# Query chunks in half sums and new instruction orders in a gated cross-attention block

### What is the reference?

```python
def _L0_xattn_ref(X, encoder_output, causal_mask, padding_mask, Wq, bq, Wk, bk, Wv, bv, Wo, bo):
    B, LQ, LKV = (4, 256, 256)
    HID, H, G = (512, 32, 8)
    q = X @ Wq.T + bq
    k = encoder_output @ Wk.T + bk
    v = encoder_output @ Wv.T + bv
    ...
    scores = jnp.einsum('bgrqd,bgkd->bgrqk', q, k) / jnp.sqrt(jnp.float32(HD))
    scores = jnp.where(causal_mask[None, None, None, :, :], -jnp.inf, scores)
    scores = jnp.where(padding_mask[:, None, None, None, :], -jnp.inf, scores)
    w = jax.nn.softmax(scores, axis=-1)
    out = jnp.einsum('bgrqk,bgkd->bgrqd', w, v)
    out = out.reshape(b, H, LQ, HD).transpose(0, 2, 1, 3).reshape(b, LQ, HID)
    return out @ Wo.T + bo

def _L0_ffn_ref(x, gate_w, up_w, down_w, gate_scale, up_scale, down_scale):
    gate = jax.nn.silu(_quantized_matmul(x, gate_w, gate_scale))
    up = _quantized_matmul(x, up_w, up_scale)
    fuse = gate * up
    return _quantized_matmul(fuse, down_w, down_scale)

x = x + jnp.tanh(g_xattn[0]) * _L0_xattn_ref(_layernorm(x, axis=-1), ctx_2048, ...)
x = x + jnp.tanh(g_ffn[0]) * _L0_ffn_ref(_layernorm(x, axis=-1), ...)
```

### Which lines change?

A chunk of q is now two pieces in TensorE's order, each with two of the four slices of the contraction (6 matmuls), so that other steps can stand between them. VectorE makes both halves of the low part of the context (`cl`), of which GpSimd made the second before; one semaphore counts both. The orders of TensorE, ScalarE, VectorE and GpSimd are new: the first half of `xl` and the second layer-norm step come ahead of the context's low part, `mxh` starts ahead of the second `spq`, and `mxh`, `warmm` and pieces of q alternate. The amount of real work is the same; TensorE's order has 7 more `warm` matmuls (6 ahead of k, one behind) and one more `warmm`. The step with `fuse_s` stands directly ahead of `kl` in both orders of VectorE.

```diff
@@ -56,23 +56,23 @@
     slab put slab*3 y*4
 """)
 PE_ORDER = order("""
-    warm*14 xT warm*8 xT warm*4 k q spk q spq warm*4 spq mxh*4 warmm*3 q mxh*2 q spq mrow mxh*2 v spq mxh*3 mrow
-    mxh v mxh sc mrow sc mxh sc wt sc mxh*2 wt sc mxg wt mrow wt sc denT wt mxg attT sc mxg mrow out mxg sc mxg
-    mrow wt*2 sc wt sc wt denT sc mxg attT wt sc mxg mrow out mxg wt*2 mrow sc denT sc x2T attT wt sc gu sc wt*2
-    gu wt out denT gu attT gu out gu down x2T gu*7 down*5
+    warm*14 xT warm*9 xT warm*9 k q*2 spk warm q*2 spq warm*4 mxh*2 spq warmm mxh warmm mxh q mxh q*3 spq mrow
+    mxh*2 v mxh v mxh*2 mrow spq warmm mxh warmm mxh sc mxh mrow mxh sc mxh*2 sc*2 mrow wt*2 sc mxg wt*2 sc mxg
+    wt denT sc wt mrow mxg sc attT mxg wt*2 sc mxg mrow out mxg sc denT mxg wt mrow sc attT mxg wt sc out sc mrow
+    wt*2 sc wt denT x2T wt sc gu sc gu wt*2 attT gu denT gu attT out*2 gu*2 x2T down gu*6 down*5
 """)
 ACT_ORDER = order("""
-    ld_ident ld_wk ld_cols warm ch xh wk ch gates wq xh wq kh mask_k qh spk wq qh wv spq_lo wq spq wo*2 qh*2 spq
-    nm spq nm exp nm exp*4 nm un exp ath exp nm exp nm exp un exp*2 ath exp nm un nm exp*2 h2h ath exp th exp fh
-    th un fh th ath fh th*2 fh*2 h2h th*2 fh th fh*2 th*2 fh th fh*2 th fh
+    ld_ident ld_wk ld_cols warm xh wk ch gates xh ch wq*2 kh mask_k qh wv spk wq qh spq_lo wq spq wo*2 qh*2 spq
+    nm*2 spq exp nm exp*2 nm exp*2 un exp*2 nm exp ath un exp nm exp nm exp ath exp*2 nm un exp h2h exp th exp fh
+    th un ath fh th*2 ath fh*2 th*2 h2h fh*2 th*2 fh th fh th fh th fh th fh*2
 """)
 DVE_ORDER = order("""
-    stats1 ln1 stats1 columns cl ln1 xl wk wq xl gates kl ql spk ql spq_hi mx*5 ql mx ql mx*7 v mx*5 atT mx atl
-    mx*7 atT mx*2 atl mx*2 x2 mx*2 stats2 ln2 atT h2l atl ga ff fl ga ff fl atT ga atl ff fl x2 ga stats2 ff ga
-    ln2 fl ff fl h2l ga ff ga ff fl ga ff fl*2 ga ff ga ff fl ga ff fl*2 ga ff y fl y*3
+    stats1 ln1 stats1 xl ln1 columns wk cl xl cl wq gates kl ql spk spq_hi ql mx*5 ql*2 mx*3 v mx*12 atT mx*3 atl
+    mx*5 atT mx*3 atl mx x2 stats2 ln2 atT h2l ga ff fl ga ff atl fl atT ga ff ga atl ff fl*2 x2 stats2 ln2 ga ff
+    ga ff h2l fl*2 ga ff ga fl ff ga ff fl ga fl ff ga ff fl ga ff fl*2 y*4
 """)
 POOL_ORDER = order("""
-    power1*2 cl wql mask_q wql*2 wvl wo xb wo cast*8 power2 cast*4 power2 ya*2
+    power1*2 wql mask_q wql*2 wvl wo xb wo cast*9 power2 cast*3 power2 ya*2
 """)
 CAST_BY = {"Pool": tuple(range(12)), "DVE": (), "ACT": ()}
 DOWN = [(0, range(0, 6), 0), (0, range(6, FT), 0), (1, range(0, 6), 0), (1, range(6, FT), 0), (1, range(0, 6), 1),
@@ -191,7 +191,7 @@
         rstd, normed = ([sem(f"{n}{i}") for i in (1, 2)] for n in ("rstd", "normed"))
 
         xT_ready, x_high, x_low = sem("xT_ready"), sem("x_high"), sem("x_low")
-        c_high, c_low = sem("c_high"), [sem("c_low0"), sem("c_low1")]
+        c_high, c_low = sem("c_high"), sem("c_low")
         k_ready, k_high, k_low = sem("k_ready"), sem("k_high"), sem("k_low")
         q_ready, q_high, q_low = sem("q_ready"), sem("q_high"), sem("q_low")
         v_ready, v_done = sem("v_ready"), sem("v_done")
@@ -305,9 +305,6 @@
                     i = int(name[-1]) - 1
                     pool.wait_ge(vareps[i], n + 1)
                     pool.tensor_tensor(rs[:, i, n:n + 1], ve[:, i, n:n + 1], mhalf[:, :], ALU.pow).then_inc(rstd[i], 1)
-                if name == "cl":
-                    pool.wait_ge(c_high, 2)
-                    pool.tensor_tensor(cl[:, 2:4, :], cin[:, 2:4, :], ch[:, 2:4, :], ALU.subtract).then_inc(c_low[1], 1)
                 if name == "mask_q":
                     pool.wait_ge(ld_masks, 16)
                     pool.tensor_scalar(mask_s[:, :, :].rearrange("p i l -> p (i l)"), masks_u8[:, 0:3 * L], -BIG, 1.0,
@@ -472,8 +469,9 @@
                 if name == "ln1":
                     normalise(0, n, xn, xin)
                 if name == "cl":
-                    dve.wait_ge(c_high, 1)
-                    dve.tensor_tensor(cl[:, 0:2, :], cin[:, 0:2, :], ch[:, 0:2, :], ALU.subtract).then_inc(c_low[0], 1)
+                    half = slice(2 * n, 2 * n + 2)
+                    dve.wait_ge(c_high, n + 1)
+                    dve.tensor_tensor(cl[:, half, :], cin[:, half, :], ch[:, half, :], ALU.subtract).then_inc(c_low, 1)
                 if name == "columns":
                     dve.wait_ge(ld_cols, 16)
                     dve.tensor_scalar(bq_c[:, :], cols[:, C_BQ:C_BK], SQK, None, ALU.mult)
@@ -622,24 +620,26 @@
                     last.then_inc(xT_ready, 1)
                 if name == "k":
                     pe.wait_ge(wk_low, 1)
-                    for i in range(2):
-                        pe.wait_ge(c_low[i], 1)
+                    pe.wait_ge(c_low, 2)
                     for k in range(KT):
                         for s, (w, d) in enumerate(three(wk_h, wk_l, ch, cl)):
                             last = mm(avb[:, 0:L], w[:, k, :], d[:, k, :], start=k == 0 and s == 0,
                                       stop=k == KT - 1 and s == 2)
                     last.then_inc(k_ready, 1)
                 if name == "q":
-                    pe.wait_ge(wq_low[n], 1)
-                    pe.wait_ge(x_low, TT)
-                    if n == 1:
-                        pe.wait_ge(k_low, 1)
-                    past(pe, q_low, n - 1)
-                    for k in range(KT):
+                    m, part = divmod(n, 2)
+                    if part == 0:
+                        pe.wait_ge(wq_low[m], 1)
+                        pe.wait_ge(x_low, TT)
+                        if m == 1:
+                            pe.wait_ge(k_low, 1)
+                        past(pe, q_low, m - 1)
+                    for k in (2 * part, 2 * part + 1):
                         for s, (w, d) in enumerate(three(wq_h, wq_l, xh, xl)):
-                            last = mm(q_banks[n], w[:, n, k, :], d[:, k, :], start=k == 0 and s == 0,
+                            last = mm(q_banks[m], w[:, m, k, :], d[:, k, :], start=k == 0 and s == 0,
                                       stop=k == KT - 1 and s == 2)
-                    last.then_inc(q_ready, 1)
+                    if part == 1:
+                        last.then_inc(q_ready, 1)
                 if name == "v":
                     if n == 0:
                         pe.wait_ge(wv_low, 1)
```

### What does the profiler show before the change?

The page is one execution under the profiler, slowest core; times in us unless marked ns, Lnnn a source line. Parts: engine busy times, 40 slices in busy tenths (PEclk is TensorE's granted clock), DMA queues, the critical chain, the costliest instruction groups (busy, mean ns, idle before and its releaser), DMA issues.

```text
span 110.7 us, 2908 instructions; the slowest of 8 cores (108.5 to 110.7 us)
## 1 busy us (share of the span) xinstructions
PE 96.2 (87%) x1173; PEld 61.8 (56%) x1173; DVE 65.3 (59%) x233; ACT 50.8 (46%) x98; POOL 43.5 (39%) x47
## 2 busy tenths in 40 slices
PE   5993898589979779888899879999999999999980
PEld 2351574146534245434254435796976899994870
DVE  0356978642986255768128973154569747786432
ACT  2307679931543737534547256555333335544000
POOL 4030698999999843214405015068102000000500
PEclk9999999967999999999999999999999999999999
DMA  1999999940009782525460073992000000000121
GB/s 39 198 229 326 325 325 351 317 162 0 3 3 282 242 251 83 184 107 162 145 271 0 1 278 104 295 386 86 3 6 0 0 6 0 0 6 0 47 95 47
DMA packets 4748, 14.85 MB, mean 134 GB/s; under 512 B 640, under 2 KB 1664, under 8 KB 4608
## 3 DMA queue, kind: packets, MB, share of 16 engines
q1 hardware_dynamic: 4304, 14.27, 39.0%
q10 hardware_dynamic: 432, 0.41, 2.0%
HBM read 14.14 MB, written 0.52 MB: 132 GB/s over the span
## 4 chain that ended last, share of the span: by engine, by line
PE 63%; DVE 14%; DMA 10%; ACT 7%; issue 2%; SPq 1%; ACTq 0%; DVEq 0%
PE quad L778 20%; PE mxb L792 9%; DMA cin<-in_ctx_t 7%; DVE junk L524 6%; PE avb L727 5%; PE quad L706 5%; ACT ws L421 4%; DMA qs<-nm 3%; PE quad L713 3%; PE mxb L752 2%; PE quad L752 2%; PE tpb L640 2%; PE mxb L686 2%; PE mxb L678 2%; PE tpb L734 1%
## 5 line engine op out<-in xcount | busy, mean ns | idle before, releaser
L524 DVE CUSTOM_DVE_ANT_0 junk<-mxb,mask_q 128x256 bf16<-128x256 f32 x64 | 23.4, 421 | 11.6 <-PE mxb L678 8.5
L421 ACT ACTIVATE ws<-quad 128x1024 f32<-128x1024 f32 x16 | 16.4, 1023 | 13.8 <-PE quad L713 13.6
L445 ACT ACTIVATE th<-quad,tanh_s 128x128 f32<-128x128 f32 x24 | 7.5, 361 | 11.7 <-PE quad L778 11.7
L778 PE MATMUL quad<-h_h,wg 128*128 128x128 f16 x96 | 12.0, 219 | 0.1
L778 PE MATMUL quad<-h_h,wu 128*128 128x128 f16 x96 | 12.0, 219 | 0.0
L778 PE MATMUL quad<-h_l,wg 128*128 128x128 f16 x96 | 12.0, 219 | 0.0
L778 PE MATMUL quad<-h_l,wu 128*128 128x128 f16 x96 | 12.0, 219 | 0.0
L706 PE MATMUL quad<-mask_k,ident_b 128*128 128x512 bf16 x32 | 9.6, 382 | 2.5 <-DMA qs<-nm 1.4
L612 PE MATMUL mxb<-warm_pe 128*128 128x512 bf16 x30 | 9.4, 469 | 1.3 <-POOL warm_pe L289 1.3
L565 DVE SCALAR_TENSOR_TENSOR ga<-th,quad 128x256 f32<-128x256 f32 x12 | 5.0, 419 | 8.4 <-ACT th L445 8.2
L792 PE MATMUL mxb<-wd,f_h 128*128 128x256 fp8e4 (+1 forms) x36 | 9.8, 308 | 0.0
(11 more groups left out here) (150 smaller groups left out, 202.5 us busy)
## 6 DMA issues: line engine op xcount, KB each, us to landing
st_f<-in_gate_w SPq DMA_DIRECT2D x3, 768.0 KB, 5.6
st_f<-in_up_w SPq DMA_DIRECT2D x3, 768.0 KB, 6.3
st_f<-in_down_w SPq DMA_DIRECT2D x2, 768.0 KB, 5.7
st_wq<-in_Wq_t SPq DMA_DIRECT2D x4, 256.0 KB, 9.2
st_wo<-in_Wo_t SPq DMA_DIRECT2D x1, 1024.0 KB, 12.1
st_wq<-in_gate_w SPq DMA_DIRECT2D x1, 768.0 KB, 6.0
st_wo<-in_up_w SPq DMA_DIRECT2D x1, 768.0 KB, 5.3
st_wq<-in_down_w SPq DMA_DIRECT2D x1, 768.0 KB, 8.2
```

The source lines that it names most:

```text
L421: act.activation(ws[:, n % WS, :, :, :, :].rearrange("p b k j q -> p b (k j q)"), quad[:, score_banks(n), :], ACT.Exp, scale=1.0 / SSC).th ...
L445: last = act.activation(th[:, n % FR, i, :], gu_banks[n][:, P * i:P * (i + 1)], ACT.Tanh, scale=tanh_s[:, f:f + 1])
L524: last = dve.tensor_tensor_reduce(junk[:, n % 4, i, :], mxb[:, b, L * i:L * (i + 1)], mask_q[:, t, :], 1.0, -3.4e38, ALU.add, ALU.max, mx[ ...
L778: last = mm(gu_banks[n][:, at:at + P], w[:, k, tile(f)], d[:, k, tile(t)], start=k == 0 and s == 0, stop=k == KT - 1 and s == 1)
```

### How fast was the old version?

| what | us |
|---|---|
| median of 3 runs | 113.39 |
| lowest and highest run | 112.25 and 115.06 |
| the profiled execution | 112.5 |
| span of its slowest core | 110.7 |
| spans of all cores | 108.5 to 110.7 |
| TensorE (PE) busy | 96.2 |
| VectorE (DVE) busy | 65.3 |
| ScalarE (ACT) busy | 50.8 |
| GpSimd (POOL) busy | 43.5 |

### Faster or slower?

Faster: a run takes 5.4% less time than it did.

| what | before | after |
|---|---|---|
| median, us | 113.62 (4 runs) | 106.94 (4 runs) |
| lowest and highest run, us | 112.25 and 115.06 | 106.78 and 108.39 |
| ratio of the times, 95% interval | | 0.9455 (0.9295 to 0.9615) |
| the profiled execution, us | 112.5 | 106.78 |
| span of its slowest core, us | 110.7 | 104.7 |

The kernel is 5.5% faster; the ratio leaves out the slow run of 108.39 us, in which one core had a granted clock of 0.984. TensorE is not busy for less time; it waits for less. These are the rows of after that answer to those of before.

What follows compares the result with a forecast made beforehand. TensorE was taken to bound the kernel from 69.3 us on, so only an earlier start gains: 1.75 us at the transposed scores, later loss and recovery cancelling, 113.4 - 1.8 = 111.6 us, range 109.6 to 113.3.

Steps and rivals of the forecast that it cites:

- the middle: First transposed scores to feed-forward: longer stall at the fifth step of scores, given back by fewer second-tile waits for maxima.
- what bounds the kernel: TensorE from 69.3 us on, 38.28 us busy of the last 41.7; gains only by letting that part start earlier.
- the late q chunks: Third and fourth q chunk on TensorE: half chunks with scores between keep the clock up; end 2 us earlier, near 25.3.
- The first scores: TensorE after k: no longer behind the second spread and four idle matmuls, so about 0.5 us earlier.
- from the chunks to the first transposed scores: Scores that began at 33.94 should begin near 32.2, a gain of 1.75 us.
- the loss that the prediction named: VectorE still waits about 2 us before the sixth maximum, since all of q stands ahead of it.
- The clock: TensorE, mean 0.88 between 20 and 34 us: half chunks keep it up; falling again with a 2 us DMA wait, 114 us.
- the low part of Wk: Front up to k: should not move; this and the low part of the context still end near 12.9 us.

### Why was the prediction wrong?

The prediction was a gain of 1.8 us, to 111.6 us; the kernel took 106.94 us, below the range of 109.6 to 113.3. The direction and the place of one gain were right, its size was too small, and a second gain of the same order was priced at nothing.

**The main cause.** The time falls by about 6 us for two reasons: in the middle, between the first transposed scores and the feed-forward part, TensorE no longer waits for row maxima and exponentials; and its clock, which before fell on most cores, stays up with the new orders of the front. The time of the kernel is that of its slowest core. The spans of single cores, over all runs of each kernel, part the two reasons:

| kernel | cores with a mean granted clock of at least 0.999 | their spans, median (lowest to highest), us | slowest core of a run, median, us |
|---|---|---|---|
| before (13 runs, beside the experiments) | 24 of 104 | 107.3 (106.4 to 109.0) | 111.3 |
| new orders of the middle alone | 8 of 32 | 104.6 (103.5 to 105.6) | 110.3 |
| new orders of the front alone | 27 of 32 | 106.7 (106.2 to 107.4) | 108.2 |
| the whole change | 29 of 32 | 103.7 (102.6 to 104.9) | 104.9 |

At the full clock the whole change is worth 3.6 us, the middle alone 2.7 and the front alone 0.6. The slowest core gains 6.4 us; the 2.8 us that are left are an estimate of what the clock gives, as the slowest core lay 4.0 us above the full-clock median before and lies 1.2 above it after. In the profiled cores TensorE reaches the first transposed scores 3.2 us earlier (30.73 instead of 33.94 us), and from there to the feed-forward part it takes 32.79 us instead of 35.42, 2.6 us less. With the new orders of the front alone the kernel took 110.24 us (ratio 0.966), and its middle kept the old waits for maxima and exponentials: 1.2, 0.8 and 1.1 us. With the new orders of the middle alone that stretch took 32.7 us instead of 34.9 (medians of the cores), while the front stayed late; the time of that kernel was too scattered to be read.

**Right: what bounds the kernel.** From the first feed-forward matmul to the end it takes 41.18 us, 41.34 before. The whole gain is an earlier start of this part: 63.52 instead of 69.36 us.

**Right in size: the late q chunks.** The prediction had the clock stay up and the fourth chunk end near 25.3 us; the clock was 1.00 between 20 and 34 us, and the chunk ended at 25.03. The first scores, forecast 0.5 us earlier, came 0.9 us earlier, at 19.09; 0.41 us of this is an earlier k. The reason given, that they no longer stand behind the second spread and four idle matmuls, holds for the spread only: the four idle matmuls still run directly ahead of them, from 18.12 us on.

**Wrong, a term of the sum: from the chunks to the first transposed scores.** The prediction let the fourth chunk end at 25.3 instead of 28.2 us, which is 2.9, and called it 2; of this it let 1.75 us arrive at the first transposed scores, because VectorE still waits for the sixth pair of maxima. They came 3.2 us earlier. That wait is there: the sixth pair begins only 2.03 us earlier, at 25.98 instead of 28.01. What the sum left out is that the new order moves one group of raw scores behind the first transposed scores, so that twelve stand ahead of them instead of thirteen; from the sixth pair to the first transposed scores it takes 4.75 us instead of 5.93. With the new orders of the front alone, where thirteen groups stand ahead, the way from the end of the fourth chunk to the first transposed scores took 6.36 us, against 5.64 before; with the whole change it took 5.70. So the loss that the prediction named is there, some 0.7 us, and the moved group gives it back. That 5.64 and 5.70 are so near is a balance of the two.

**Wrong, the step that failed most: the middle.** It was expected to lose something at the fifth transposed scores, which were taken to stand ahead of the sums with the values, and to win that back by fewer waits for maxima in the second tile: zero in all. The middle became 2.6 us shorter on the profiled cores, 3.0 between the medians. The order was misread: in both orders two sums with the values stand ahead of the fifth scores, and it is the fourth scores that now come ahead of both sums. The wait at the fifth scores was 0.55 us, against 0.65 before. And the waits for maxima in the second tile were not made up by a loss: before, TensorE waited 1.2 us inside the raw scores of the second tile and 0.8 us ahead of a transpose of maxima, and 1.1 us more for exponentials. VectorE needs four passes of 0.35 us, 1.4 us, for a group of raw scores of that tile. Before, the eight groups started 1.3 to 7.2 us apart, some with a single step of scores between them; the new order spreads them evenly, 1.7 to 3.0 us apart, and those 3.1 us of waits are gone. They stood in the waits of the profile before, by line and cause, and could have been summed. Which single move removes which wait was not tried. Part of the gain is given back by a new wait for the second layer norm, 0.9 us on the profiled core. GpSimd now casts a ninth weight slab ahead of it; the cast starts when the slab has landed, and the small power step of the layer norm runs behind it:

```profile
58.83 1.47 POOL L339 CAST wd<-st_f 128x1536 fp8e4<-128x1536 f32 x1 [2.29 <-DMA st_f<-in_down_w]
60.26 0.55 POOL L307 TENSOR_TENSOR rs<-ve,mhalf 128x1 f32<-128x1 f32 x1
```

VectorE had the input of that step ready at 58.51 us. The four cores on which this wait is longest, 0.7 to 1.4 us, are the four with the longest spans after the change, 104.0 to 104.7 us; it is the next thing to move.

**The clock: right that it matters, priced too low.** On the profiled core of before the third q chunk ran at the 1.2 GHz level: 12 matmuls took 2.75 us, 1.48 for the fourth at 2.4. From the first scores to the end of the fourth chunk it took 8.31 us there, 6.63 to 6.64 on the three cores whose clock held in that stretch, and 5.94 with the change: of the 2.4 us that are won there, 1.7 are the clock and 0.7 the order. But that core, with a mean clock of 0.985, had lost little. In the 13 runs of before the slowest core had a mean of 0.954 to 0.969 in twelve, and the prediction took its gain off the median time, which such cores set. With the change but whole late chunks the kernel took 107.75 us, and 10 of 32 cores had a mean below 0.99; with the change it was 1 of 32. With only the three idle matmuls of before moved between the scores it was 64 of 88, before 78 of 104, and the time did not change (0.9975). So the halves are one part of what keeps the clock up; which other move of the front keeps it was not tried. In the middle of the profiled cores the clock has no part: it was 1.00 before and after.

**Missed: the low part of Wk.** Before, VectorE took 1.61 us for it, while GpSimd made the second low part of the context. Timeline of the two engines before,

```profile
11.25 1.61 DVE L491 SCALAR_TENSOR_TENSOR wk_l<-st_wk,wk_h 128x512 f16<-128x512 f32 x1
```

```profile
11.15 1.16 POOL L310 TENSOR_TENSOR cl<-cin,ch 128x512 f16<-128x512 f32 x1 [2.85 <-ACT ch L373]
```

and of VectorE after, where GpSimd has nothing to do then:

```profile
9.87 0.68 DVE L489 SCALAR_TENSOR_TENSOR wk_l<-st_wk,wk_h 128x512 f16<-128x512 f32 x1
```

The same instruction takes 0.68 us. That pays for the context's second low part on VectorE (0.68 us). The prediction had k unmoved; it starts 0.41 us earlier on the profiled cores and 0.13 us between the medians of all cores. These medians lie at 12.54 to 12.98 us in the three kernels with the old front and at 12.05 to 12.41 in the three with the new; that the low part of Wk alone does this was not tried. The Trainium skill, "SBUF — State Buffer", section "Who interferes with whom", says that a VectorE instruction with two inputs in SBUF contends with a GpSimd instruction that reads SBUF; the trace agrees, with 1.61 against 0.68 us.

### What carries over to other kernels?

Cut two timelines at landmarks that both orders share, and count the steps of each engine between them in both orders. A distance carries over only where the same steps stand between in the same order; here one group of scores fewer was worth 0.7 us. Before calling a reordered middle neutral, sum the waits of the bounding engine there by line and cause: here 3.1 of 4.5 us were waits for passes of VectorE and ScalarE, and all of those could be covered by other work. Where the clock differs between cores and runs, compare the spans of the cores that kept it; here that parted 3.6 us of order from some 2.8 of clock. When an order is changed in several places, hybrids of the old and the new order, cut at a step at which both have done the same work, tell the parts apart in two runs.

### What did the runs show of the hardware?

TensorE's clock fell to its lower level without a long pause of the engine. On the profiled core of before, TensorE was busy 6.12 us of the 8 between 18 and 26 us, and waited 0.99, 0.30 and 0.30 us ahead of the fall:

```profile
18.00:26.00 8.00, 6.12 (x42) 2.85 (x43) 4.00 (x19) 4.84 (x8) 7.46 (x8) 0.81 0.65 224
```

With the change but whole late chunks it fell on three cores of one execution and stayed on five, after the same waits of 0.66 and 0.27 us on all eight. Moving three idle matmuls moved the fall rather than removed it. The Trainium skill, "TensorE: Matmul & The Clock Gate", section "What's actually happening", says that the clock is gated by how busy the engine has been of late. The falls shown here agree as far as they follow waits for VectorE, and the five cores that kept the clock after the same waits show that it was a close thing.

A core with a fallen clock costs the whole kernel: cores with a mean clock of 0.980 to 0.985 had a median span of 109.0 us before, 1.7 us more than those at 0.999 and above, and with the change but whole late chunks 105.2 us, 1.4 us more.

VectorE instructions with two inputs in SBUF took far longer behind a GpSimd subtraction that had started just before them: 1.61 against 0.68 us for the low part of Wk, and 1.13 against 0.16 us for the small step that makes `fuse_s`, which now ends before GpSimd's subtraction begins. Which of the two starts first decides: on seven cores of before GpSimd's subtraction started 0.05 to 0.10 us ahead of the low part of Wk, and this took 1.60 to 1.66 us. On the eighth, core 1, VectorE started 0.29 us ahead; it took 0.68 us, and GpSimd 1.41 instead of 1.16:

```profile
10.20 0.68 DVE L491 SCALAR_TENSOR_TENSOR wk_l<-st_wk,wk_h 128x512 f16<-128x512 f32 x1
```

```profile
10.49 1.41 POOL L310 TENSOR_TENSOR cl<-cin,ch 128x512 f16<-128x512 f32 x1 [1.84 <-ACT ch L373]
```

The low part of k stood behind the step with `fuse_s`: before it started 0.19 us after its input was there (15.16 and 14.97), after the change 0.04 us (14.58 and 14.54).
